# Items kept in SBUF, four pairs of buffers merged, a new order of the engines, in a two-block recommender

**Profile.** The page is one execution under the profiler, slowest core; times in us unless marked ns, Lnnn a source line. Parts: engine busy times, 40 slices in busy tenths (PEclk is TensorE's granted clock), DMA queues, the critical chain, the costliest instruction groups (busy, mean ns, idle before and its releaser), DMA issues. The chain is left out here.

```text
span 804.4 us, 15862 instructions
## 1 busy us (share of the span) xinstructions
PE 521.4 (65%) x6552; PEld 308.9 (38%) x6552; DVE 389.5 (48%) x986; ACT 327.2 (41%) x405; POOL 257.8 (32%) x262
## 2 busy tenths in 40 slices
PE   0003357645854793489484847597599999997763
PEld 0001126423632462256252623255246556443321
DVE  4411406812790199029554746066478866642100
ACT  0000123331420462055241525264377877876644
POOL 6777160673077007701607072504300000000000
PEclk9999975875865797589766886689599999999778
DMA  7888331233035103410303086945661674979998
GB/s 177 43 26 26 15 22 6 17 24 15 3 24 24 7 2 25 25 5 4 26 2 24 13 162 91 139 149 138 86 207 64 219 245 139 360 291 408 350 409 354
DMA packets 39910, 87.80 MB, mean 109 GB/s; under 512 B 9216, under 2 KB 22656, under 8 KB 39840
## 3 DMA queue, kind: packets, MB, share of 16 engines
q1 hardware_dynamic: 31648, 78.40, 27.0%
q0 software_dynamic: 8192, 8.40, 23.1%
HBM read 35.57 MB, written 51.20 MB: 108 GB/s over the span
## 5 line engine op out<-in xcount | busy, mean ns | idle before, releaser
L385 POOL DMA_INDIRECT emb<-item_emb,idx x256 | 256.3, 1001 | 312.6 <-DVE seq L468 234.5
L1105 PE MATMUL dbl<-items,FT 64*128 64x500 f32 x400 | 118.8, 693 | 37.3 <-issue 16.8
L1006 ACT ACTIVATE ost<-dbl 128x1000 f32<-128x1000 f32 x100 | 99.7, 1003 | 53.1 <-PE dbl L1105 30.5
L1105 PE MATMUL dbl<-wbd,seqT 64*64 64x64 f32 x1024 | 58.3, 293 | 91.2 <-issue 91.1
L563 DVE TENSOR_REDUCE st<-dbl 128x16 f32<-128x1024 f32 x16 | 19.6, 1224 | 162.8 <-PE dbl L1105 107.4
L1105 PEld LDWEIGHTS dbl<-wbd,seqT 64*64 64x64 f32 x1024 | 43.7, 192 | 113.9 <-issue 113.7
L1105 PEld LDWEIGHTS dbl<-items,FT 64*128 64x128 f32 x400 | 36.4, 204 | 73.8 <-issue 64.8
L859 ACT ACTIVATE V<-dbl 128x1024 f32<-128x1024 f32 x16 | 16.4, 1025 | 104.5 <-PE dbl L1105 60.2
L1110 PE MATMUL dbl<-ident,seq 128*128 128x128 f32 x128 | 19.6, 304 | 59.0 <-issue 57.8
L1105 PE MATMUL dbl<-KT,QT 64*64 64x64 f32 x1024 | 32.1, 256 | 36.5 <-remote 19.8
L859 ACT ACTIVATE seqT<-dbl 128x1024 f32<-128x1024 f32 x16 | 16.4, 1025 | 89.6 <-issue 37.3
(11 more groups left out here) (171 smaller groups left out, 910.9 us busy)
## 6 DMA issues: line engine op xcount, KB each, us to landing
scores_out<-ost SPq DMA_DIRECT2D x100, 500.0 KB
items<-items_t SPq DMA_DIRECT2D x100, 250.0 KB
emb<-item_emb,idx POOLq DMA_INDIRECT x256
zq<-tri_c SPq DMA_DIRECT2D x1, 384.0 KB
wbd<-weights SPq DMA_DIRECT2D x2, 160.0 KB
diag<-diag_c SPq DMA_DIRECT2D x1, 256.0 KB
ids_i<-ids_tok SPq DMA_DIRECT2D x1, 128.0 KB, 2.1
idl_i<-ids_last SPq DMA_DIRECT2D x2, 64.0 KB
```

The source lines that it names most:

```text
L385: pool.indirect_dma_start(out=emb[:, u, D * t:D * t + D], out_offset=None, in_=item_emb, in_offset=bass.IndirectOffsetOnAxis(ap=idx[:, col ...
L1006: act.activation(ost[:, q % OUTS, :, :], home["L", j][:, :].rearrange("p (h n) -> p h n", h=2)[:, :, 0:NB], ACT.Copy).then_inc(l_out, 1)
L1105: return pe.matmul(o, l, r, start=start, stop=True, skip_group_check=True)
```

**Starting point.**

| What | Value |
|---|---|
| Time, median of 3 runs | 805.61 us (805.05 to 807.34) |
| The profiled execution, its span | 806.18 us, 804.4 us |
| PE busy | 521.4 us (65%) |
| DVE busy | 389.5 us (48%) |
| ACT busy | 327.2 us (41%) |
| POOL busy | 257.8 us (32%) |
| HBM read, written | 35.57 MB, 51.20 MB |

**Task.**

```python
mask = (input_ids != NUM_ITEMS)[..., None]              # B=512 sequences, S=64 tokens, D=64
seq = (item_emb[input_ids] + pos_emb[None]) * mask
for i in range(2):                                       # two blocks, one head
    q = layernorm(seq, ln1_g[i], ln1_b[i])
    x = mha(q, seq, Wq[i], bq[i], Wk[i], bk[i], Wv[i], bv[i]) + q   # causal, key and query masks
    x = layernorm(x, ln2_g[i], ln2_b[i])
    seq = (relu(x @ W1[i] + b1[i]) @ W2[i] + b2[i] + x) * mask
seq_emb = layernorm(seq, lnf_g, lnf_b)[:, -1, :]         # last token alone: (512, 64)
return seq_emb @ out_item_emb.T                          # (512, 25000) float32
```

**Patch.** The items, 25 chunks of 2,000 bytes a partition, are loaded once into 25 buffers instead of once per batch into a ring of 8. Four big tiles now share room with others (`xn` with `seq`, `att` with `seqT`, `PT` with `QT`, `HT` with `KT`), and the waits follow. The order of the calls in a body, and `TURNS`, are new on VectorE, ScalarE and TensorE; the turn and product of half 0 (`front_turn`, `back_z`) and `back_out` now end body n instead of opening the next.

```diff
-        xn = sb("xn", [P, U, W])
+        xn = seq
-        att = sb("att", [P, U, W])
-        PT = sb("PT", [P, U, W])
+        att = seqT
+        PT = QT
-        HT = sb("HT", [P, U, W])
+        HT = KT
-        items = sb("items", [P, RING, NB])
+        items = sb("items", [P, CH, NB])
...
-            def load_items(q):
-                b, c = by_unit[q]
-                sp.dma_start(items[:, q % RING, :], items_t[c]).then_inc(l_load[q % RING], 16)
-
-            for q in range(RING):
-                load_items(q)
+            first = 0
+            for g, many in enumerate(GROUPS):          # GROUPS = (13, 12)
+                sp.wait_ge(s_seq[1], g + 1)
+                for c in range(first, first + many):
+                    sp.dma_start(items[:, c, :], items_t[c]).then_inc(l_load[g], 16)
+                first += many
             for q in range(NT * CH):
...
-                if q + RING < NT * CH:
-                    load_items(q + RING)
...
             def front_seqT(i, p):
                 if i > 0:
-                    act.wait_ge(p_K[p], i)
-                    act.wait_ge(p_V[p], i)
+                    act.wait_ge(p_PT[p], i)
...
             def front_keys(i, p):
                 if i > 0:
-                    act.wait_ge(p_S[p], i)
+                    act.wait_ge(s_ss[p], i)
...
             def back_hidden(i, p):
                 act.wait_ge(s_ss[p], i + 1)
-                if i > 0:
-                    act.wait_ge(p_Y[p], i)
+                act.wait_ge(p_S[p], min(i + 2, STEPS))
```

More of the change, by code:

```diff
@@ L79, in build @@
         cq = sb("cq", [P, 1])
-        ids_i = sb("ids_i", [P, n_tiles], I32)
-        ids_f = sb("ids_f", [P, n_tiles])
-        ids_n = sb("ids_n", [P, n_tiles])
         idx = sb("idx", [P, n_tiles], I32)
         mask = sb("mask", [P, n_tiles])
-        idl_i = sb("idl_i", [P, QL], I32)
         mlast = sb("mlast", [P, QL])
@@ L92, in build @@
         V = sb("V", [P, U, W])
-        xn = sb("xn", [P, U, W])
+        ids_i = KT[:, 0, 0:n_tiles].bitcast(I32)
+        ids_f = KT[:, 1, 0:n_tiles]
+        ids_n = KT[:, 2, 0:n_tiles]
+        idl_i = KT[:, 3, 0:QL].bitcast(I32)
+        xn = seq
         xT = sb("xT", [P, U, W])
         QT = sb("QT", [P, U, W])
-        att = sb("att", [P, U, W])
-        PT = sb("PT", [P, U, W])
+        att = seqT
+        PT = QT
         zq = sb("zq", [P, U, W])
@@ L213, in build @@
         FC = 2 * LC
-        RING = 8
+        GROUPS = (13, 12)
         OUTS = 4
@@ L238, in build @@
         NF_DVE = F_ZN2
-        l_load = [sem(f"l_load{i}") for i in range(RING)]
+        l_load = [sem(f"l_load{i}") for i in range(len(GROUPS))]
         l_mm = sem("l_mm")
@@ L271, in build @@
         TURNS = (
[3 rows of a table removed]
-            ("var", 0, 2, 3), ("seqT", 1, 0, 1), ("tok", 0, 2, 2), ("tok", 1, 2, 0),
[8 rows of a table removed]
[12 rows of a table added]
         )
@@ L465, in pre_raw @@
                 if i > 0:
-                    dve.wait_ge(p_seqT[p], i)
-                    dve.wait_ge(s_xn[p], i)
+                    dve.wait_ge(p_xT[p], i)
                 dve.tensor_tensor(tiles(seq, p), tiles(emb, p), pos_b, ALU.add).then_inc(s_raw[p], 1)
@@ L535, in pre_norm @@
                 dve.wait_ge(s_rsq, root_at[i])
-                if i > 0:
-                    dve.wait_ge(p_xT[p], i)
+                dve.wait_ge(p_seqT[p], i + 1)
                 dve.tensor_tensor(tiles(xn, p), tiles(seq, p), spread(small(MEAN, p)),
@@ L565, in front_shift @@
             def front_shift(i, p):
-                if i > 0:
-                    dve.wait_ge(p_PT[p], i)
+                dve.wait_ge(p_K[p], i + 1)
+                dve.wait_ge(p_V[p], i + 1)
                 dve.wait_ge(s_max[p], i + 1)
@@ L770, in body @@
                 if 0 <= n - 1 < STEPS:
+                    front_offs(n - 1, 1)
+                if 0 <= n < STEPS:
+                    pre_seq(n, 0)
+                if 0 <= n - 1 < STEPS:
                     front_max(n - 1, 0)
+                    front_shift(n - 1, 0)
+                if 0 <= n - 3 < STEPS:
+                    last_scores(n - 3)
+                if 0 <= n - 1 < STEPS:
+                    front_max(n - 1, 1)
                 if 0 < n - 4 < STEPS and (n - 4) % 2:
@@ L774, in body @@
                 if 0 <= n - 1 < STEPS:
[L775 to L779, removed]
+                    front_shift(n - 1, 1)
+                    front_sum(n - 1, 0)
+                    front_qmask(n - 1, 0)
+                    front_norm(n - 1, 0)
                 if 0 < n - 4 < STEPS and (n - 4) % 2:
                     final_norm2(n - 4)
-                if 0 <= n - 1 < STEPS:
-                    front_sum(n - 1, 0)
-                    front_qmask(n - 1, 0)
                 if 0 <= n - 3 < STEPS:
                     last_probs(n - 3)
+                if 0 <= n - 2 < STEPS:
+                    back_out(n - 2, 0)
                 if 0 <= n - 1 < STEPS:
-                    front_max(n - 1, 1)
-                    front_shift(n - 1, 1)
-                    front_norm(n - 1, 0)
+                    front_sum(n - 1, 1)
                     front_qmask(n - 1, 1)
-                    front_sum(n - 1, 1)
                     front_norm(n - 1, 1)
                 if 0 <= n - 2 < STEPS:
-                    back_out(n - 2, 0)
                     back_out(n - 2, 1)
-                    last_columns(n - 2)
                 if 0 <= n < STEPS:
                     pre_bn(n, 0)
-                if 0 <= n - 3 < STEPS:
-                    last_turned(n - 3)
+                if 0 <= n - 2 < STEPS:
+                    last_columns(n - 2)
                 if 0 <= n - 1 < STEPS:
@@ L805, in body @@
                     pre_raw(n, 1)
+                if 0 <= n - 3 < STEPS:
+                    last_turned(n - 3)
+                if 0 <= n < STEPS:
                     pre_seq(n, 1)
@@ L808, in body @@
                     last_centre(n - 2)
+                if 0 <= n < STEPS:
+                    pre_bn(n, 1)
                 if 0 <= n - 3 < STEPS:
                     last_attended(n - 3)
+                if 0 <= n < STEPS:
+                    pre_var(n)
                 if 0 <= n - 1 < STEPS:
                     back_square_sum(n - 1, 1)
+                if 0 <= n - 2 < STEPS:
+                    last_var(n - 2)
                 if 0 <= n - 3 < STEPS:
                     last_store(n - 3)
[L815 to L818, removed]
                 if 0 <= n - 1 < STEPS:
                     back_var(n - 1)
-                if 0 <= n < STEPS:
-                    pre_var(n)
                 if 0 <= n < STEPS + 2:
                     roots(n)
-                if 0 < n - 3 < STEPS and (n - 3) % 2:
-                    final_sums(n - 3)
                 if 0 <= n - 2 < STEPS:
@@ L830, in body @@
                     pre_norm(n, 0)
+                if 0 < n - 3 < STEPS and (n - 3) % 2:
+                    final_sums(n - 3)
                 if 0 <= n - 1 < STEPS:
@@ L833, in body @@
                 if 0 <= n - 2 < STEPS:
-                    back_key_sum(n - 2, 0)
+                    back_key_sum(n - 2, 1)
+                if 0 <= n < STEPS:
+                    pre_norm(n, 1)
                 if 0 < n - 3 < STEPS and (n - 3) % 2:
@@ L838, in body @@
                 if 0 <= n - 2 < STEPS:
-                    back_key_sum(n - 2, 1)
+                    back_key_sum(n - 2, 0)
                     back_key_mask(n - 2)
[L841 to L844, removed]
                 if 0 <= n - 1 < STEPS:
@@ L848, in body @@
                     front_offs(n, 0)
-                    front_offs(n, 1)
+                if 0 < n - 3 < STEPS and (n - 3) % 2:
+                    final_out(n - 3)
             for n in range(STEPS + 5):
@@ L883, in front_query @@
                 if i > 0:
-                    act.wait_ge(p_S[p], i)
+                    act.wait_ge(p_z[p], i)
                 evict(i, p, "Q", QT, p_Q, s_Q, ACT.Identity, bias=vec8[:, 0:1], scale=0.125)
@@ L891, in front_turned @@
             def front_turned(i, p):
-                if i > 0:
-                    act.wait_ge(p_z[p], i)
+                act.wait_ge(p_S[p], i + 1)
                 evict(i, p, "PT", PT, p_PT, s_PT)
@@ L1013, in body @@
                     front_seqT(n, 0)
+                if 0 <= n - 3 < STEPS:
+                    last_keep(n - 3)
                 if 0 <= n - 1 < STEPS:
[L1015 to L1024, removed]
                     back_square(n - 1, 1)
                     back_z(n - 1, 1)
+                if 0 <= n < STEPS:
+                    front_seqT(n, 1)
                 if 1 <= n - 4 <= STEPS:
@@ L1030, in body @@
                     drain(n - 4, 3)
+                if 0 <= n - 2 < STEPS:
+                    back_tokens(n - 2, 1)
+                    back_tokens(n - 2, 0)
                 if 0 <= n < STEPS:
[L1032 to L1039, removed]
+                    front_values(n, 1)
                 if 0 <= n - 2 < STEPS:
                     last_affine(n - 2)
```

(152 more changed lines are left out.)

**Forecast.** The prediction took DMA to bound the kernel from 705 us on and a ring of latencies before that. 805.6 - 24 (end) - 16 (steps) = 766 us, 8 times in 10 between 728 and 796.

**Effect.** Slower: a run takes 2.2% more time than it did.

The kernel became slower: 827.33 us (817.62 to 829.81) against 807.25 us (804.49 to 813.76), both medians of 10 runs, a ratio of 1.022 with a 95% interval of 1.018 to 1.026.

What follows compares the result with a forecast made beforehand.

Steps and rivals of the forecast that it cites:

- the new order should shorten VectorE's wait for the scores: Steps before the end: xT, Q and scores of half 1 come earlier, saving 2 us on each of 8 steps, 16 us.
- a ring of latencies: Before 705 us: no engine is full, and each step is bounded by latencies through the in-order engines.
- one more engine that is not full: Stretch 150 to 210 us: POOL busy 32 of 60 us, listed with PE 36, DVE 24 and ACT 15.
- that wait, 234 us: Steps before the end: POOL waits 234 us for VectorE's first addition, listed as part of the latency ring.
- the waits of the merged tiles: Steps: shared tiles add waits, but those followed end before the roots that the same step needs anyway; no cost counted.
- the three that the prediction followed: Shared-tile waits in the steps: eviction of seqT behind PT, K behind the sum of squares, H behind S.
- The rival that the prediction named: Merged tiles tie halves and steps together; 8 rings grow over 4 us each, over 32 us: about 814 us; slower 0.10.
- the end, 24 us: From 705 us on: removing loads from the DMA-bound last 50 products saves 18 and about 6 us, 24 us.
- 6 and 18 us: End: about 6 us saved between 705 and 750 us, where PE is busy, and 18 us in the last 54 us.
- the sum's own prices: End: at 369 GB/s a product takes 2.08 us with loads, 1.39 us with stores only.
- the loads that left the stretches before the end: Earlier stretches: 19.2 MB of vanished loads lie on no full queue; no gain counted.

**Why the prediction was wrong.**

**The main cause.** The change made the kernel slower, 827.3 against 807.3 us, because the new order makes the gather of half 1 begin just before TensorE makes the z of the same half (the attention's product with the values, which the next norm needs), and while a gather runs TensorE gets those many short matmuls through only in fits, with long stops and at the end one or a few at a time. In both orders VectorE's addition that frees the gather's buffer stands behind the sum of squares of half 0's z. In the old order TensorE makes the two z one after the other; in the new one the z of half 0 ends the body before, and half 1's follows only after two turns (transposes on TensorE). At one step VectorE's addition begins at 316.0 us, the gather runs from 317.5 to 337.2 us, and the 128 matmuls of z take from 316.9 to 341.1 us; the 128 of half 0, made just before the gather, took 2.4 us (311.3 to 313.7). A last-token operation, the sum of squares, the roots and all that follow on VectorE wait for them, so that VectorE works 3.7 us in that gather. In the old order z ends at 303.4 us, the gather begins at 303.8, and VectorE does 21.0 us of work while it runs. This happens at six steps, with ScalarE idle for 14.9 to 23.2 us each time. The order alone, on the kernel before with nothing merged and the items reloaded, took 839.8 against 806.4 us; the old order on the changed kernel took 795.9 us; and the changed kernel with GpSimd alone made to wait for that z, so that the gather starts 2.8 us after the addition instead of 0.3, took 789.2 instead of 827.3 us.

**The step that failed: the new order should shorten VectorE's wait for the scores, 2 us on each of 8 steps, 16 us in all.** The order cost 33 us on the kernel before. The wait for the scores did shorten, from 162.8 to 124.2 us in the changed kernel; but VectorE's waits behind the crawling z grew by more (94.2 instead of 7.8 us at the last-token operation, 28.6 instead of 7.5 at the sum of squares). A shorter wait was counted as time won. Freed of the collision, by GpSimd's wait, the new order took 789.2 us where the old one on the same tiles took 795.9: 6.7 us, under half of the 16. The prediction treated the step as a ring of latencies whose links keep their length wherever they stand. They don't: the matmuls of one z take 2.4 us outside a gather and 24 us in one, and the order decides which ones stand in one. The page of before already had the signs: POOL, busy 31.8 of 60 us, was read as one more engine that is not full, where it should have been read as the time in which others crawl (146.5 us of PE's idle time on the matmul line were put down to "issue" in the waits view of before, and the granted clock was 0.66 in that stretch). The order also moves the start of the gathers, because VectorE's addition releases them; the prediction listed that wait, 234 us, and drew nothing from it.

**What held in the main: the waits of the merged tiles do not eat the gain.** With them and the resident items in the old order the kernel took 795.9 us, 10 us less than before. They are not free, though: its end gained 17.6 us, so up to 7 us were lost ahead of it, and VectorE's addition, which now waits until the tile that shares its room is turned, stood 43.0 us in five bodies. That wait is none of the three that the prediction followed; how much of the 7 us is its doing, and how much that of the 25 loads, is not shown. The rival that the prediction named, tiles that tie halves and steps together, was thus the wrong one, though its time of 814 us was on the right side of the change.

**What was mis-sized: the end, 24 us.** It gained 17.7 us: 49.7 to 42.1 and 49.7 to 39.6 us for the last two pairs of bodies, where 6 and 18 us had been forecast. The 6 was close (7.6). The 18 was not (10.1). By the sum's own prices, 2.08 and 1.39 us a product, the last 25 products take 52.0 us with loads and 34.7 without; they took 49.7 and 39.6. The stores alone were not slower than loads and stores had been together: from 798.4 to 823.7 us they ran at 400 GB/s, where the sum took 369. The time is at the two ends of the stretch, which the sum priced at the full rate: 3.2 us pass before the first drain's end, and 5.8 us while the last stores land, so that the mean is 324 GB/s (columns: stretch, length, busy us and instructions of PE, PEld, DVE, ACT and POOL, granted clock, DMA share, GB/s).

```profile
789.90:793.10 3.20, 3.16 (x8) 1.52 (x10) 0.00 (x0) 0.99 (x1) 0.00 (x0) 0.50 0.03 10
798.40:823.70 25.30, 18.55 (x78) 6.99 (x74) 0.00 (x0) 19.85 (x20) 0.00 (x0) 0.98 1.02 400
823.70:829.50 5.80, 0.00 (x0) 0.00 (x0) 0.00 (x0) 0.02 (x1) 0.00 (x0) 0.50 0.53 212
```

In between, the chain that ended last is the drain of a buffer and then its store in turn, four buffers to a round,

```profile
806.87 1.01 ACT ost L1003
807.90 4.28 DMA scores_out<-ost
812.21 1.01 ACT ost L1003
813.24 4.17 DMA scores_out<-ost
817.43 1.01 ACT ost L1003
```

which is 5.2 to 5.3 us a round, 1.3 us a product.

**What was right, but small:** the prediction counted nothing for the loads that left the stretches before the end, and no gain shows there (with the new tiles and items in the old order, the square roots of the ninth body start at 685.1 us, against 681.8 before). Their new place does not matter either: with the 25 loads moved clear of the gathers the changed kernel took 825.0 us.

**What stays open** is what the matmuls lack during a gather. Most of their gaps are put down to "issue": the profile shows nothing that they wait for. Fetching of instructions is one candidate. The Trainium skill, "Runtime: NRT & Kernel Launch", section "Instruction fetch mechanics", says that each engine's sequencer fetches its next instructions by a DMA queue of its own, in blocks of 16 KiB, mostly hidden. The profile page of after agrees in the size (0.87 MB in 53 packets on the instruction queue q8 is 16.4 KB each). The gather from 317.5 to 337.2 us, in which z crawls, has one such packet, at 318.4 us; whether a fetch comes late beside a gather, no run here shows.

**What to carry to other kernels.**

A stretch of gathers is not free time for the other engines: ask which of TensorE's work will stand in it, and put there other engines' work, not the many short matmuls that the next step waits for. That long matmuls are the better choice for TensorE there is suggested by the counts below, but no run tried it. When an order is changed, follow also what it releases; here one addition a few microseconds earlier against z made a loss of 33 us out of moves that were to bring 16, and one wait on the gather's side, which delays the "idle" engine, gave 38 us. Read the idle time that is put down to "issue" by stretch, against the busy time of the engine that gathers.

**What the runs showed that was not expected.**

- While gathers run, TensorE is slowed. In a window of 19.7 us with 16 gathers PE worked 3.7 us; in the 24.4 us from its end to the next gather 21.1 us. The twelve gathers behind the first long one in the changed kernel have 64 to 136 matmuls each, whatever they are: in the six that belong to half 1 this was 2.9 to 8.5 us of work, in the six that belong to half 0 9.6 to 11.9 us. With 2 gathers of 16 the weight loads' idle time put down to "issue" on the matmul line fell from 322.4 to 141.1 us in the kernel before, and the kernel from 806 to 580 us.
- VectorE ran at full rate in a gather where its work was ready: the ten small operations of the roots took 0.2 to 0.3 us each, one right behind the other, inside a gather at 310 us in the old order. In the long first gather of the start, 64 tiles without a pause, it too went in steps: from 70 to 81 us in the changed kernel such operations of 0.19 us mostly began 1.4 us apart.
- The crawl costs clock as well. The granted clock was 0.88 from 304.4 to 317.5 us, with PE busy 12.1 of 13.1 us; it fell to 0.59, a mix of 1.2 and 2.4 GHz, in the gather in which z crawled, with PE busy 3.7 of 19.7 us, and was still 0.50, 1.2 GHz throughout, from 337.2 to 344.0 us.
